# Router rows of a gated block turned by one-pass transposes and one addition

### What is the reference?

```python
x = x + tanh(g_xattn) * xattn(ctx, ctx, layernorm(x), ssm_kernel, D)
z = layernorm(x)                                  # 8 samples x 128 rows x 256
router_logits = z @ router_w + router_b           # 8 experts
top_k_probs, top_k_indices = top_k(softmax(router_logits), 2)
gates = top_k_probs / sum(top_k_probs), at the two indices
combined = sum over e of gates[e] * gelu(z @ expert_w[e] + expert_b[e])
x = x + tanh(g_ffn) * (combined @ out_w + out_b)
```

### Which lines change?

The doubled identity, the operation of GpSimd that makes it and its semaphore are gone. Each of the four turns of a group is a transpose against a 16 x 16 piece of the identity, and its 16 columns go to PSUM. One VectorE reduction of a group adds the two halves, from PSUM to SBUF, and the maxima and the search for their indices read the sums there. The sum of the channels of sample 5 waits for that reduction (the bank it reuses has then been read) where it waited for the indices.

```diff
--- before.py
+++ after.py
@@ -100,7 +100,6 @@
         rw_t = sb("rw_t", [P, C * E])
         rwlast = sb("rwlast", [P, E])
         rw_pair = sb("rw_pair", [P, C * 2 * E], F32R)
-        twice = sb("twice", [2 * E, E])
         ident = sb("ident", [P, P])
         dcol = sb("dcol", [H, 1])
         gains = sb("gains", [P, 2])
@@ -117,8 +116,8 @@
         junk = sb("junk", [P, L])
         eids = sb("eids", [P, E])
         stats = zq_t[:, 0:BG * 6]
-        at = list(accumulate_widths([BG * 8, BG * 8, BG, BG, 2 * BG, BG * E, B * E]))
-        top, topi, gap, tgap, gate2, lesser_t, gates_t = [ctxT_t[:, i:j] for i, j in zip([0] + at, at)]
+        at = list(accumulate_widths([BG * 8, BG * 8, BG, BG, 2 * BG, BG * E, B * E, BG * E]))
+        top, topi, gap, tgap, gate2, lesser_t, gates_t, logits_t = [ctxT_t[:, i:j] for i, j in zip([0] + at, at)]
         topi = topi.bitcast(U32)
         scratch = nc.dram_tensor("kpad_dram", [H, L + P], F32, kind="Internal").ap()
 
@@ -164,7 +163,8 @@
         last_banks = (zbank, red[0])
         zbanks = (zbank, red[1], obank, red[0], zbank, red[1], zbank, red[1])
 
-        lgv = red[1][:, 0:BG * E].rearrange("p (b e) -> p b e", b=BG)
+        lgv = logits_t.rearrange("p (b e) -> p b e", b=BG)
+        lg_pairs = red[1][:, 0:BG * 2 * E].rearrange("p (b k e) -> p b e k", b=BG, k=2)
         routing = zbank[:, C * P:2 * C * P]
         topv = routing[:, 0:BG * 8].rearrange("p (b e) -> p b e", b=BG)
         topfv = routing[:, BG * 8:BG * 10].rearrange("p (k b) -> p k b", k=2)
@@ -189,7 +189,6 @@
         zeroed = sem("zeroed")
         constants_ready = sem("constants_ready")
         identity_ready = sem("identity_ready")
-        twice_ready = sem("twice_ready")
         pool_products_ready = sem("pool_products_ready")
         pool_folded = sem("pool_folded")
         inverse_std_ready = sem("inverse_std_ready")
@@ -245,6 +244,7 @@
         x1_ready = sem("x1_ready")
         z_low_ready = sem("z_low_ready")
         router_split_ready = sem("router_split_ready")
+        logits_summed = sem("logits_summed")
         tops_ready = sem("tops_ready")
         tops_copied = sem("tops_copied")
         gap_ready = sem("gap_ready")
@@ -474,8 +474,6 @@
             pool.wait_ge(zeroed, 1)
             pool.affine_select(out=ident[:, :], in_=ident[:, :], compare_op=ALU.not_equal, fill=1.0, base=0,
                                pattern=[[-1, P]], channel_multiplier=1).then_inc(identity_ready, 1)
-            pool.wait_ge(identity_ready, 1)
-            pool.tensor_tensor(twice[:, :], ident[0:2 * E, 0:E], ident[0:2 * E, E:2 * E], ALU.add).then_inc(twice_ready, 1)
             pool.memset(neghalf[:, :], -0.5).then_inc(zeroed, 1)
             pool.iota(eids[:, :], pattern=[[1, E]], base=0, channel_multiplier=0,
                       allow_small_or_imprecise_dtypes=True).then_inc(constants_ready, 1)
@@ -807,7 +805,7 @@
                 if b == BG:
                     pe.wait_ge(logits_evacuated, 1)
                 if b == BG + 1:
-                    pe.wait_ge(indices_ready, 1)
+                    pe.wait_ge(logits_summed, 1)
                 if FOLDED_BY_DVE[g]:
                     pe.wait_ge(dve_folded, sum(len(i) for i in FOLDED_BY_DVE[:g + 1]))
                 if FOLDED_BY_POOL[g]:
@@ -847,11 +845,10 @@
 
             def route_rows(g):
 
-                pe.wait_ge(twice_ready, 1)
                 pe.wait_ge(logits_evacuated, g + 1)
                 for b in range(BG):
-                    last = pe.matmul(red[1][:, E * b:E * (b + 1)], lgT_sb[:, P * b:P * (b + 1)], twice[:, :],
-                                     start=True, stop=True)
+                    last = pe.transpose(red[1][:, 2 * E * b:2 * E * (b + 1)], lgT_sb[:, P * b:P * (b + 1)],
+                                        ident[0:2 * E, 0:2 * E])
                 last.then_inc(logit_rows_ready, 1)
 
             def experts(n, b, k):
@@ -1105,6 +1102,8 @@
             def choose_values(g):
 
                 dve.wait_ge(logit_rows_ready, g + 1)
+                dve.tensor_reduce(lgv, lg_pairs, mybir.AxisListType.X, ALU.add).then_inc(logits_summed, 1)
+                dve.wait_ge(logits_summed, g + 1)
                 for b in range(BG):
                     dve.max(topv[:, b, :], lgv[:, b, :]).then_inc(tops_ready, 1)
                 dve.wait_ge(tops_ready, BG * (g + 1))
```

### What does the profiler show before the change?

How to read it: one execution, slowest core, us unless ns; L and a number is a source line. 1 busy time by engine, 2 the same in 40 slices (tenths; PEclk the granted TensorE clock), 3 DMA queues, 4 the chain that set the end, 5 groups by cost and what they waited for, 6 DMA issues and landing times.

```text
span 112.1 us, 1945 instructions
## 1 busy us (share of the span) xinstructions
PE 104.3 (93%) x586; PEld 89.4 (80%) x586; DVE 89.6 (80%) x295; ACT 57.7 (51%) x145; POOL 61.8 (55%) x82
## 2 busy tenths in 40 slices
PE   4946999999999999999999999999999999999970
PEld 4936988788989977867788888887788888888960
DVE  0166699999999999999999979688189987767860
ACT  4051749265418095674469697965444352442510
POOL 4015798999999959999999999900000000000000
PEclk9996799999999999999999999999999999999999
DMA  2845999557837451003000000000000111010122
GB/s 68 266 153 168 264 369 337 175 146 213 249 114 223 137 152 49 0 3 94 0 6 0 0 0 0 0 0 0 0 0 6 47 47 27 19 50 11 36 60 80
DMA packets 11091, 10.00 MB, mean 89 GB/s; under 512 B 1314, under 2 KB 11082, under 8 KB 11082
## 3 DMA queue, kind: packets, MB, share of 16 engines
q1 hardware_dynamic: 9570, 8.78, 26.5%
q10 hardware_dynamic: 1512, 1.12, 3.3%
HBM read 8.82 MB, written 1.07 MB: 88 GB/s over the span
## 4 chain that ended last, share of the span: by engine, by line
PE 50%; DVE 22%; POOL 12%; DMA 7%; issue 5%; ACT 1%; SPq 1%; DVEq 0%; POOLq 0%
PE ring L878 11%; PE ring L880 11%; PE ring L879 11%; DVE zq_t L1065 6%; POOL zq_t L419 5%; DVE zq_t L1067 5%; DMA ctx_t<-in_ctx 4%; PE red L819 3%; DVE kv_t L387 3%; DMA dcol<-in_L_xattn_D 2%; DVE zq_t L1070 2%; DVE zq_t L1069 2%; PE red L745 2%; PE zbank L922 2%; POOL kv_t L387 2%
## 5 line engine op out<-in xcount | busy, mean ns | idle before, releaser
L1165 DVE SCALAR_TENSOR_TENSOR mix_t<-ring,ctxT_t,mix_t 128x256 f32<-128x256 f32 x53 | 25.4, 482 | 6.0 <-ACT ring L633 4.3
L633 ACT ACTIVATE ring<-ring 128x512 f32<-128x512 f32 (+1 forms) x32 | 18.1, 567 | 18.6 <-PE ring L880 18.5
L387 POOL TENSOR_TENSOR kv_t<-ctxT_t 128x320 f32<-128x320 f32 x25 | 21.5, 886 | 8.4 <-ACT ctxT_t L545 6.0
L878 PE MATMUL ring<-w_hi_t,zT_hi_t 128*128 128x512 f32 (+1 forms) x64 | 25.5, 399 | 0.0
L880 PE MATMUL ring<-w_hi_t,zT_lo_t 128*128 128x512 f32 (+1 forms) x64 | 24.6, 384 | 0.0
L879 PE MATMUL ring<-w_lo_t,zT_hi_t 128*128 128x512 f32 (+1 forms) x64 | 24.6, 384 | 0.0
L795 PE MATMUL ring<-kv_t,toep_t 128*128 128x288 f32 x64 | 21.4, 416 | 0.0
L796 PEld LDWEIGHTS ring<-kv_t,toep_t 128*128 128x128 f32 x64 | 12.2, 190 | 3.4
L880 PEld LDWEIGHTS ring<-w_hi_t,zT_lo_t 128*128 128x128 f32 x64 | 12.0, 188 | 2.5
L878 PEld LDWEIGHTS ring<-w_hi_t,zT_hi_t 128*128 128x128 f32 x64 | 12.0, 188 | 2.2
L879 PEld LDWEIGHTS ring<-w_lo_t,zT_hi_t 128*128 128x128 f32 x64 | 12.1, 189 | 1.9
(11 more groups left out here) (139 smaller groups left out, 182.4 us busy)
## 6 DMA issues: line engine op xcount, KB each, us to landing
ctx_t<-in_L_ffn_expert_w SPq DMA_DIRECT2D x8, 256.0 KB, 4.3
toep_t<-kpad_dram SPq DMA_DIRECT2D x3, 512.0 KB, 6.7
x_t<-in_x SPq DMA_DIRECT2D x8, 128.0 KB
out<-x_t SPq DMA_DIRECT2D x7, 128.0 KB
wlast_t<-in_L_ffn_expert_w SPq DMA_DIRECT2D x1, 768.0 KB, 6.3
ctx_t<-in_ctx ACTq DMA_DIRECT2D x2, 256.0 KB, 3.1
zq_t<-in_x ACTq DMA_DIRECT2D x2, 256.0 KB, 4.6
ctx_t<-in_ctx SPq DMA_DIRECT2D x2, 256.0 KB, 4.7
```

The source lines that it names most:

```text
L387: eng.tensor_tensor(dst, head.unsqueeze(1).to_broadcast([P, HB + 1, HD * CB]), windows(ctxT_t, g, h, HB + 1), ALU.mult).then_inc(done, 1)
L633: act.activation(y, y, ACT.Gelu_apprx_tanh).then_inc(gelu_ready, 1)
L878: pe.matmul(y, hi, whi, start=(c == 0), stop=False)
L1165: dve.scalar_tensor_tensor(out=acc, in0=block_bank(n)[:, L * e:L * (e + 1)], scalar=gate, in1=acc, op0=ALU.mult, op1=ALU.add).then_inc(mix ...
```

### How long did it take before?

| what | us |
|---|---|
| time, median of 3 runs | 113.68 (113.64 to 114.54) |
| span of the profiled execution, first to last instruction | 112.1 |
| TensorE matmul busy (586 instructions) | 104.3 (93%) |
| VectorE busy (295) | 89.6 (80%) |
| GpSimd busy (82) | 61.8 (55%) |
| ScalarE busy (145) | 57.7 (51%) |
| 50.0 to 56.4 us: TensorE / VectorE / GpSimd busy | 6.18 / 6.10 / 6.40 |
| 77.0 to 85.0 us: TensorE / VectorE / GpSimd busy | 8.00 / 4.59 / 0.00 |

### What happened to the run time?

Run time went down by 0.6%.

The changed kernel took 113.06 us, the kernel before 113.66 us (medians of 22 runs each). The ratio is 0.994, with a 95% interval of 0.992 to 0.9961: faster by 0.6%, under 1% and clear of noise. Some executions are in a slower state; ratios with their intervals, and the spans of many executions, leave them out, while the medians of times hold all. The profiled executions had spans of 110.9 us and 112.1 us.

What follows compares the result with a forecast made beforehand. It took the second group's turn on TensorE to be on the chain of waits, with VectorE deciding what reaches the end: 0.47 - 0.23 = 0.24 us, so 113.68 - 0.24 is about 113.4 us; 8 in 10 between 113.1 and 113.9.

Steps and rivals of the forecast that it cites:

- The first group gives nothing: First group's turn on TensorE: a faster turn only lengthens the wait for GpSimd's two folds, ending at 56.24 us; gain nothing.
- VectorE's chain, and not TensorE's saving, decides behind the turn: Behind the second group's turn: VectorE's 0.24 us, not TensorE's 0.47, should reach the end.
- The price put on the addition: VectorE adding the halves before the second group's maxima: 0.23 us, from a 128x64 operation on the same bank sort.
- One reading: TensorE's next expert product, at 84.98 us, needs the first half of the accumulations that end at 85.98.
- the size of the saving on TensorE: Second group's turn: eight passes of 0.98 us become four transposes of about 0.13 each, some 0.51, saving 0.47 us.
- the forecast's own sum: Second group's maxima on VectorE: TensorE's saving less the addition, 0.47 - 0.23 = 0.24 us earlier.

### Why was the prediction wrong in its size and right in its mechanism?

- **The main cause.** The kernel is faster because the turn of the second group's router rows on TensorE, which lies on the chain that sets the end, shrank from 0.98 to 0.35 us. 0.36 us of the 0.63 reach the end: the stretch from that turn to the last addition measured 28.73 us before and 28.37, 28.38 and 28.37 us in three traces with the whole change (one of them with GpSimd's operation put back eight times). The spans of 42 executions with the change and 48 without differ by 0.35 us in the mean. With the transposes in the second group alone the stretch was 28.35 us; with them in the first group alone 28.73 us.

- **The first group gives nothing: right.** The forecast was that TensorE would only wait longer for GpSimd's folds. The wait grew from 0.22 to 0.87 us, and the channel sum came 6.87 us after the folds began, before and after. With the transposes in the first group alone the time was 113.64 us beside 113.62, and the median span 111.6 us as before.

- **VectorE's chain, and not TensorE's saving, decides behind the turn: right.** The forecast was that the added operation would take its part of the saving from the gates, and so from the bank that the next expert product (block 20) writes. Before the change that product's weight load started just as VectorE gave the bank back, at 84.92 us: both engines were ready together. After it the load waited 0.21 us for the accumulation, and what reached the product was VectorE's gain of 0.41 us. With the addition left out (so that the lower parts of the router's weights are missing from the logits) the wait was gone and the turn's full 0.63 us arrived at that product, 0.57 us at the end. With an extra VectorE copy alone, behind the old products, the end came 0.21 us later. The two effects add up to 0.57 - 0.21 = 0.36 us. The price put on the addition, 0.23 us, was also right: it lasted 0.23 us and moved the maxima by 0.26. One reading was loose: the product does not need half of the three accumulations that end at 85.98 us, only the first of them.

- **The step that failed: the size of the saving on TensorE.** It was put at 0.47 us, from four transposes at 0.13 us each, 0.51 together. They took 0.35 us together, about 0.09 each, so 0.63 us were saved. The price came from transposes of full 128 x 128 tiles in the channel sums (2.04 us for sixteen), while the router's have 16 rows and 16 columns. The trace's rows by line show it (ns, least, median, most), for the kernel before and then for the kernel after:

```profile
L853 PEld LDWEIGHTS red<-twice,qT_t x16: 181/187/187, 52.2 to 81.0; 16*128 16x128 f32 x16
```

```profile
L850 PEld LDWEIGHTS red<-ident,qT_t x8: 133/136/137, 51.2 to 79.5; 16*128 16x128 f32 x8
```

  Each load of the same 16 x 128 operand takes 136 ns in a transpose and 187 ns in an fp32 product, and there are half as many. With 0.63 us in place of 0.47 the forecast's own sum gives 0.63 - 0.26 = 0.37 us in place of 0.24, and about 113.3 us in place of 113.4. That is how much earlier the maxima start after the turn (0.65 us for 1.02), and within 0.01 us of what reaches the end. The Trainium skill, Perfetto Trace Analysis, section "Transposes", says that a transpose should be issued as one and not as an ordinary product, since it skips the arithmetic. The trace agrees that it is faster, with 0.98 us against 0.35; that the arithmetic is the reason no run here shows. The Trainium skill, TensorE: Matmul & The Clock Gate, section "Terms", gives its transpose mode as four times faster for fp32. In this turn it was 0.98 / 0.35 = 2.8 times, against products that also added the halves; here the measurement decides.

- **What the range missed, and what stays open.** The measured 113.06 us lies 0.04 us under a range that began at 113.1. With the right size of the saving the sum gives about 113.3 us, inside the range, so the mis-sized term alone did not put the result outside. The medians moved by 0.60 us, and the interval of the ratio begins at 0.39% (about 0.44 us), while the traces show 0.36 us and the spans 0.35. The same kernel timed again gave 113.27 us beside 113.42, a ratio of 0.9981 (0.9945 to 1.0016), so the larger figure was not repeated. The operation of GpSimd that the change drops doesn't make up for the difference: done eight times over it left the time at 113.03 us beside 113.27 for the changed kernel. Start times of the second turn spread over 1.3 us between executions, from 78.95 to 80.27, with no order by kernel. That the remaining 0.2 us or so is scatter between executions fits all runs but is not shown.

### What carries over to other kernels?

A saving on the engine that is on the chain is worth what the next engine's chain lets through: follow the saved result to the first wait that another engine releases (here a PSUM bank given back by VectorE). Where both engines were ready there together before the change, as here, take the smaller of the two gains (0.41 and 0.63 us); where one had slack, take the slack off first. Price an instruction by rows of its own shape and kind; a 128 x 128 transpose is a poor price for one of 16 x 16. When the front of a kernel varies by more than the change is worth, measure a stretch from the changed step to the end, since here it repeated within 0.03 us, and check it against the spans of many executions; the medians of time of two comparisons of the same pair differed by 0.60 and 0.15 us.

### What did the runs show of the hardware that was not expected?

- The weight load of a 16 x 128 fp32 operand took 136 ns in a transpose and 187 ns in an fp32 product, on top of the halved number of passes (four for eight).
- The 128 x 64 reduction from PSUM took 0.23 us, as long as the comparison of the same size in the same stage (0.23 us), and the four maxima behind it took 0.38 us from SBUF where they had taken 0.40 from PSUM.
- The landing of the same 256 KB context loads differed by 1.0 us between two executions (4.58 and 3.60 us on the chain of waits), more than twice the effect under study.
